# A decoder on one core: self-attention with narrow reciprocals, statistics and weights prepared for the next stage, biases added on VectorE

### What is the reference?

```python
x = x + _L0_attn_ref(_layernorm(x), ...)      # state-space mixer
x = x + _L0_xattn_ref(_layernorm(x), ctx, ctx, mask, ...)
x = x + _L0_ffn_ref(_layernorm(x), ...)       # per-token int8 activations, int8 weight
x = x + _L1_attn_ref(_layernorm(x), ...)      # causal self-attention, 32 heads of 16
x = x + _L1_xattn_ref(_layernorm(x), ctx, mask, ...)  # 32 query heads, 8 key heads of 128
x = x + _L1_ffn_ref(_layernorm(x), ...)       # int4 weight plus a delta, bias
```

```python
scores = einsum('bqhd,bkhd->bhqk', rope(q), rope(k)) * scale
probs = softmax(where(causal, scores, min))
out = einsum('bhqk,bkhd->bqhd', probs, v).reshape(b, s, d) @ wo
...
return einsum('bsi,oi->bso', xq, w_dq) + bias          # L0_ffn
return einsum('bsi,oi->bso', x, W + delta_weight) + bias  # L1_ffn
```

### Which lines change?

The sums are inverted at 32 columns, and a copy spreads the inverse to 512. ScalarE takes v before the exponentials of the second group. Self-attention gathers the row statistics of the next norm as rows are finished, and GpSimd makes the factors at its end. The query weight and the first key and value weights of the next stage are loaded within self-attention, and the four pieces of the query weight are turned and split in its last four steps; cross-attention shares its rows between ScalarE and VectorE. VectorE adds the biases in both linear layers.

```diff
 class RowStatistics:
+    def gather(self, b):
+        _, B, D = self.X.shape
+        row, x = self.part(self.stats, b, 6), self.part(self.X[:].rearrange("p b d -> p (b d)"), b, D)
+        self.nc.vector.bn_stats(row, x).then_inc(self.stats_done, 1)
+    def mean(self, dve, b):
+        dve.wait_ge(self.stats_done, b + 1)
+        self.nc.vector.bn_aggr(self.held.mv[:, b, :], self.stats[:, 6 * b:6 * b + 6]).then_inc(self.mv_done, 1)
+    def factor(self, pool, first, last=None):
+        end = first + 1 if last is None else last + 1
+        rstd = self.held.rstd[:, first:end]
+        pool.wait_ge(self.mv_done, end)
+        self.nc.gpsimd.tensor_scalar(rstd, self.held.mv[:, first:end, 1], 1.0, LN_EPS, ALU.mult, ALU.add).then_inc(self.pow_done, 1)
+        ...
+        self.nc.gpsimd.tensor_tensor(rstd, rstd, power, ALU.pow).then_inc(self.rstd_done, 1)
...
 def quantised_linear
-                pool.wait_ge(s_in, 16 * N_IN)
-                for b in range(B):
-                    pool.wait_ge(norm.rows_done if layer == 1 else s_plain, b + 1)
-                    nc.gpsimd.tensor_tensor(X[:, b, :], X[:, b, :], bias[:], ALU.add).then_inc(s_sum, 1)
+                def add_bias(b):
+                    if b == 0:
+                        dve.wait_ge(s_in, 16 * N_IN)
+                    dve.wait_ge(norm.rows_done if layer == 1 else s_plain, b + 1)
+                    nc.vector.tensor_tensor(X[:, b, :], X[:, b, :], bias[:], ALU.add).then_inc(s_sum, 1)
...
+                        if b >= 3:
+                            add_bias(b - 3)
                         if b >= 4:
                             add_scaled(b - 4)
                     for b in range(B - 4, B):
+                        if b + 1 < B:
+                            add_bias(b + 1)
                         add_scaled(b)
...
                     for b in range(B):
                         norm.low(dve, b)
+                    for b in range(B):
+                        add_bias(b)
...
 def cross_attention
-        norm = TokenNorm(..., stats=qk[:, GD:GD + 6 * B], known=layer == 0, shared=layer == 0)
+        norm = TokenNorm(..., known=True, shared=True)
-        made = KT if layer == 0 else 0
+        made = KT
-                    load_qkv(sp, 0)
-                if layer == 1:
-                    sp.wait_ge(s_read, KT)
...
-                if layer == 0:
-                    norm.even_rows_and_highs(act)
-                else:
-                    norm.high(act)
+                norm.even_rows_and_highs(act)
...
-                    norm.factors(pool)
...
                 if layer == 1:
-                    norm.statistics(dve)
+                    norm.shift_rows(dve)
                     split_weights(first_pieces)
                 if layer == 0:
                     norm.shift_rows(dve)
-                    norm.odd_rows(dve)
-                else:
-                    norm.rows(dve)
+                norm.odd_rows(dve)
...
 def self_attention
-        spread = [raw[0][:, i, :].rearrange("p (i k) -> p i k", k=P) for i in range(2)]
+        spread = [sb(f"sa_spread{i}", [P, HT // 2, P]) for i in range(2)]
-        total, inv = sb("sa_total", [P, H]), sb("sa_inv", [P, D])
+        total, inv = (sb("sa_" + n, [P, H]) for n in ("total", "inv"))
+        inv_wide = sb("sa_inv_wide", [P, D])
...
+        NEXT = [(B - 1, 2), (B - 1, 3), (B, 0), (B, 1)]
...
+                sp.wait_ge(s_wlo, 3)
+                sp.dma_start(raw[0][:], t["L1_xattn_Wq"][0:D, :].rearrange("(g p) k -> p g k", p=P)).then_inc(s_next, 16)
+                for j, name in enumerate(("Wk", "Wv")):
+                    sp.dma_start(held.raw_kv[:, j], t["L1_xattn_" + name][0:P, :]).then_inc(s_next, 16)
...
                 run_steps(pool, step)
+                row_statistics.factor(pool, 0, B - 2)
+                row_statistics.factor(pool, B - 1)
...
+                def turn_next_weight(m, bank):
+                    if m == 0:
+                        pe.wait_ge(s_next, 48)
+                        pe.wait_ge(s_free, B)
+                        pe.wait_ge(s_v, B)
+                    if m >= 2:
+                        pe.wait_ge(s_next_lo, m - 1)
+                    for g in range(KT):
+                        last = nc.tensor.transpose(bank[:, g * P:(g + 1) * P], raw[0][:, g, m * P:(m + 1) * P], ident[:])
+                    last.then_inc(s_next_T, 1)
...
+                def take_next_weight(m, bank):
+                    if m == 0:
+                        act.wait_ge(s_proj, 2 * B)
+                    act.wait_ge(s_next_T, m + 1)
+                    nc.scalar.activation(held.wide_hi[:, m], bank, ACT.Copy).then_inc(s_next_hi, 1)
...
+                    if c == 1 and has(b):
+                        take_v(b)
                     if has(n, N):
                         exponentials(n, b, c)
-                    if c == 1 and has(b):
-                        take_v(b)
...
-                    nc.vector.reciprocal(inv[:].rearrange("p (h d) -> p h d", d=DH), over(total[:], 2, DH)).then_inc(s_inv, 1)
+                    nc.vector.reciprocal(inv[:], total[:]).then_inc(s_inv, 1)
+                    dve.wait_ge(s_inv, b + 1)
+                    nc.vector.tensor_copy(inv_wide[:].rearrange("p (h d) -> p h d", d=DH), over(inv[:], 2, DH)).then_inc(s_wide, 1)
...
+                def split_next_weight(m, bank):
+                    dve.wait_ge(s_next_hi, m + 1)
+                    nc.vector.tensor_tensor(held.wide_lo[:, m], bank, held.wide_hi[:, m].bitcast(F32), ALU.subtract).then_inc(s_next_lo, 1)
...
                     if c == 3 and has(b - 1):
                         add_output(b - 1)
+                        dve.wait_ge(s_added, b)
+                        row_statistics.gather(b - 1)
+                    if c == 3 and isinstance(b, int) and b == B - 1:
+                        for row in range(B - 1):
+                            row_statistics.mean(dve, row)
+                    if c == 3 and isinstance(b, int) and b == B:
+                        row_statistics.mean(dve, B - 1)
```

More of the change, by code:

```diff
@@ L72, in __init__, with part @@
         self.nc, self.X, self.held, self.stats = nc, X, held, stats
+        self.factors = 0
         self.stats_done, self.mv_done, self.pow_done, self.rstd_done = (sem(tag + n) for n in ("stats", "mv", "rpow", "rstd"))
+    def part(self, ap, b, n):
+        return ap[:, b * n:(b + 1) * n] if isinstance(b, int) else ap[:, bass.ds(b * n, n)]
     def take(self, dve, b):
-        row = self.stats[:, 6 * b:6 * b + 6]
-        self.nc.vector.bn_stats(row, self.X[:, b, :]).then_inc(self.stats_done, 1)
-        dve.wait_ge(self.stats_done, b + 1)
[L80 to L88, removed]
+        self.gather(b)
+        self.mean(dve, b)
+    def gather(self, b):
[3 more added lines that the diff above has]
+    def mean(self, dve, b):
+        dve.wait_ge(self.stats_done, b + 1)
+        self.nc.vector.bn_aggr(self.held.mv[:, b, :], self.stats[:, 6 * b:6 * b + 6]).then_inc(self.mv_done, 1)
[4 more added lines that the diff above has]
+        self.nc.gpsimd.tensor_scalar(rstd, self.held.mv[:, first:end, 1], 1.0, LN_EPS, ALU.mult, ALU.add).then_inc(self.pow_done, 1)
+        self.factors = self.factors + 1
+        pool.wait_ge(self.pow_done, self.factors)
+        power = self.held.power[:].to_broadcast([P, end - first]) if last is not None else self.held.power[:]
+        self.nc.gpsimd.tensor_tensor(rstd, rstd, power, ALU.pow).then_inc(self.rstd_done, 1)
 class Grid:
@@ L578, in cross_attention @@
         qk = sb(tag + "qk", [P, QK])
-        norm = TokenNorm(nc, X, ident, held, q_hi, q_lo, sb, sem, tag + "ln_", stats=qk[:, GD:GD + 6 * B], known=layer == 0, shared=layer == 0)
+        norm = TokenNorm(nc, X, ident, held, q_hi, q_lo, sb, sem, tag + "ln_", known=True, shared=True)
         wq_hi, wq_lo = ([first, sb(tag + n, [P, KT, GD], F32R)]
@@ L796, in turn_weights @@
                         if m < NQKV:
-                            pe.wait_ge(s_raw_qkv, h * 48 + 48)
+                            if s is not None:
+                                pe.wait_ge(s_raw_qkv, h * 48)
                         else:
                             pe.wait_ge(s_raw_o, h * 16 + 16)
-                        if s is None and m >= 2:
-                            pe.wait_ge(s_wlo, m - 1)
+                        if s is None and m >= made + 2:
+                            pe.wait_ge(s_wlo, m - made - 1)
                         for j, src in enumerate(piece(m, buffer)[2]):
@@ L1225, in self_attention, with next_weight @@
         N_IN = 4
-        s_of_four = sem("sa_sof_four")
+        s_of_four, s_wide = (sem("sa_s" + n) for n in ("of_four", "wide"))
+        row_statistics = RowStatistics(nc, X, held, sb("sa_row_stats", [P, B * 6]), sem, "sa_row_")
+        s_next, s_next_T, s_next_hi, s_next_lo = (sem("sa_s" + n) for n in ("next", "next_T", "next_hi", "next_lo"))
+        def next_weight(b, c):
+            if isinstance(b, int) and (b, c) in NEXT:
+                m = NEXT.index((b, c))
```

(28 more changed lines are left out.)

### Where does the old version spend its time?

How to read it: one execution, slowest core, us unless ns; L and a number is a source line. 1 busy time by engine, 2 the same in 40 slices (tenths; PEclk the granted TensorE clock), 3 DMA queues, 4 the chain that set the end, 5 groups by cost and what they waited for, 6 DMA issues and landing times. The chain is left out here.

```text
span 3426.3 us, 60072 instructions
## 1 busy us (share of the span) xinstructions
PE 3190.1 (93%) x20043; PEld 2666.8 (78%) x20043; DVE 2356.8 (69%) x4175; ACT 1963.1 (57%) x4195; POOL 847.3 (25%) x963
## 2 busy tenths in 40 slices
PE   6999999999999999999889999997688799999995
PEld 5788878888887888888778888885455588888884
DVE  7567676666766666676767767778677566666675
ACT  5676767677666776767644444443476444444441
POOL 0222222312223221222433333323110122222221
PEclk9999999999999999999999999998899899999998
DMA  2211111011111101111111111100100100101001
GB/s 80 71 32 43 41 41 34 27 41 37 41 40 41 35 26 44 40 40 41 46 58 32 32 37 45 31 17 4 51 1 0 52 32 32 37 28 42 32 1 47
DMA packets 112672, 124.19 MB, mean 36 GB/s; under 512 B 10513, under 2 KB 68258, under 8 KB 112370
## 3 DMA queue, kind: packets, MB, share of 16 engines
q1 hardware_dynamic: 112370, 120.30, 11.6%
HBM read 113.98 MB, written 6.29 MB: 35 GB/s over the span
## 5 line engine op out<-in xcount | busy, mean ns | idle before, releaser
L2295 DVE SCALAR_TENSOR_TENSOR mb_conv<-mb_padded,mb_conv_w,mb_conv 128x512 f32<-128x512 f32 x480 | 359.7, 751 | 98.5 <-ACT mb_conv L2134 57.5
L298 PE MATMUL mb_ps_x<-held_ctx_hi,held_wide_hi 128*128 128x256 f32 x1024 | 302.4, 295 | 11.5 <-ACT mb_gate L2164 11.5
L1829 POOL TENSOR_TENSOR mb_hid<-mb_hid,mb_dt 128x512 f32<-128x512 f32 x128 | 133.1, 1045 | 643.7 <-ACT mb_hid L2155 643.7
L299 PE MATMUL mb_ps_x<-held_ctx_lo,held_wide_hi 128*128 128x256 f32 x1024 | 290.1, 283 | 0.0
L300 PE MATMUL mb_ps_x<-held_ctx_hi,held_wide_lo 128*128 128x256 f32 x1024 | 289.8, 283 | 0.0
L298 PE MATMUL mb_ps_x<-held_ctx_hi,mb_wx_hi 128*128 128x512 f32 x640 | 267.9, 419 | 4.3 <-PEq L145 4.2
L921 ACT ACTIVATE xa_probs<-xa_masked,xa_softmax 128x128 f32<-128x128 f32 x512 | 199.8, 391 | 124.5 <-DVE xa_softmax L1098 124.5
L914 ACT ACTIVATE xa_o_hi<-xa_ps_o 128x512 fp32r<-128x512 f32 x128 | 76.6, 598 | 313.8 <-PE xa_ps_o L300 313.7
L300 PE MATMUL mb_ps_x<-held_ctx_hi,mb_wx_lo 128*128 128x512 f32 x640 | 254.4, 397 | 0.0
L299 PE MATMUL mb_ps_x<-held_ctx_lo,mb_wx_hi 128*128 128x512 f32 x640 | 254.1, 397 | 0.0
L1840 POOL TENSOR_TENSOR mb_squares<-mb_squares 128x256 f32<-128x256 f32 x128 | 123.2, 962 | 514.0 <-ACT mb_squares L2185 513.9
(11 more groups left out here) (416 smaller groups left out, 9433.0 us busy)
## 6 DMA issues: line engine op xcount, KB each, us to landing
held_raw_a<-L_attn_in_proj_w SPq DMA_DIRECT2D x144, 256.0 KB, 2.7
held_raw_kv<-L_attn_out_proj_w SPq DMA_DIRECT2D x64, 256.0 KB, 3.1
held_raw_a<-L_xattn_wq SPq DMA_DIRECT2D x8, 1024.0 KB, 5.4
held_raw_a<-L_xattn_wo SPq DMA_DIRECT2D x8, 1024.0 KB, 5.1
held_raw_a<-L_xattn_Wq SPq DMA_DIRECT2D x8, 1024.0 KB, 5.5
held_raw_a<-L_xattn_Wo SPq DMA_DIRECT2D x8, 1024.0 KB, 5.3
mb_segment<-mb_sum_rows SPq DMA_DIRECT2D x256, 8.0 KB
mb_segment<-mb_sum_cols SPq DMA_DIRECT2D x256, 8.0 KB
```

Of the source, the lines that this page charges most:

```text
L298: nc.tensor.matmul(dst, a_hi, b_hi, start=first, stop=False)
L299: nc.tensor.matmul(dst, a_hi, b_lo, start=False, stop=False)
L1829: nc.gpsimd.tensor_tensor(rows, rows, over(dt[:, b, heads_of], 2, PH), ALU.mult).then_inc(s_hdt, 1)
L2295: nc.vector.scalar_tensor_tensor(out=conv[:, part, :], in0=padded[:, part, j:j + P], scalar=taps[j], in1=conv[:, part, :], op0=ALU.mult, o ...
```

### How long did it take before?

| what | value |
|---|---|
| time, median of 3 | 3429.84 us |
| profiled execution, its own time | 3428.06 us |
| span of the profile | 3426.3 us |
| PE (TensorE) busy | 3190.1 us (93%) |
| DVE (VectorE) busy | 2356.8 us (69%) |
| ACT (ScalarE) busy | 1963.1 us (57%) |
| POOL (GpSimd) busy | 847.3 us (25%) |
| self-attention, 2500 to 2550 us: PE, DVE, ACT busy | 43.78, 37.55, 34.82 of 50 us |
| granted TensorE clock there | 1.00 of full speed |
| boundary, 2650 to 2700 us: PE, DVE busy; clock | 30.25, 28.21 of 50 us; 0.73 |
| end, 3350 to 3426 us: PE, DVE, POOL busy; clock | 40.63, 38.41, 13.31 of 76 us; 0.82 |

### Did it help?

The kernel now needs 0.95% less time.

The changed kernel takes 3397.3 us (median of four runs, 3397.03 to 3400.63), and the kernel before, with one more run beside it, 3429.69 us: 32.4 us less, a ratio of 0.9905 with a 95% interval of 0.9893 to 0.9917. The profiled execution took 3397.12 us with a span of 3395.4 us.

What follows compares the result with a forecast made beforehand. Self-attention was taken as a ring of three engines, TensorE busiest, with the wide reciprocal delaying the next maximum and exponentials. Savings of 17 + 6 + 5 + 2.5 = 30.5 us gave 3399 us, between 3384 and 3412 us.

Steps and rivals of the forecast that it cites:

- four terms: Savings forecast: 17 us in self-attention's blocks, 6 us net at the boundary, 5 us in the last linear layer, 2.5 us in the first.
- the largest: Self-attention: a narrow reciprocal and copy take 2.5 us off the chain in each of eight blocks; 2.1 us counted, 17 us.
- the two of the linear layers: VectorE adding biases instead of GpSimd: last layer saves about 5 us before its weight split, first layer net 2.5 us.
- TensorE's 3 us of idle time: Self-attention: TensorE idles about 3 us in a 26.8 us block, so 2.1 us a block was counted as saved.
- Taking v early: Self-attention: taking v ahead of the exponentials may give a little more; no size given.
- The boundary: Self-attention's last addition to next projection: 20.7 us falls to about 10 us; attention's tail gains about 4.5 us; net 6 us.
- The 4.5 us: Tail of self-attention: cost of four weight turns and, behind the last row, its statistics and GpSimd's factor.
- a handful of places: First linear layer: 0.8 us saved at each of these, less payment for the bias additions, net 2.5 us.
- The feared ways: Strongest way to the other side: TensorE's order, a longer tail and held output banks give 3438 us; slower had chance 0.02.
- The reciprocal's wait: Feared in self-attention: this wait is replaced by TensorE's order of work; no separate size or chance.
- The tail did lengthen: Feared at self-attention's end: four extra weight turns and the final statistics lengthen the tail by 10 us; no separate chance.
- The early bias additions: Feared in the linear layers: these additions on VectorE hold up the first output banks; no separate size or chance.

### Why was the prediction right, and where its steps missed?

The forecast was 3399 us, in 3384 to 3412 us, and 3397.3 us was measured. It was a sum of four terms, and errors in them cancelled: the largest was too big and the two of the linear layers were too small. That the total came within 2 us of the measured time is in good part luck.

**The main cause.** Marks in the traces divide the gain. The stretch from self-attention's first operation to cross-attention's first projection became 17.3 us shorter (287.02 to 269.71 us), and the two linear layers 11.7 us. These are 29.0 us of the 30.9 us by which the last addition comes earlier. Of the first part 11.2 us are the reciprocal's: with the narrow reciprocal and its copy alone the stretch was 275.79 us, and the kernel took 3416.68 us against 3430.72 us. Of the second part 9.7 us came back when GpSimd was kept busy on an unused tile while VectorE still added the biases; that kernel took 3406.82 us, 9.5 us more than the changed kernel.

**The reciprocal was on the path, as forecast, but worth 11.2 and not 17 us.** The forecast took 2.5 us of VectorE work out of each of eight blocks and counted 2.1 us of it. A block is the time from one sequence's addition to X to the next. The work was read nearly right: 3.35 us became 0.34 + 0.43 us, 2.6 us less. (The 0.18 us taken for the narrow reciprocal was that of a tile of 4 columns, not 32.) But with the narrow reciprocal alone the steady block fell from 27.10 to 25.74 us, 1.36 us. The step that failed is taking nearly all of TensorE's 3 us of idle time in a block as room for the saving. These are TensorE's only waits in one block of the kernel before, 2580.35 to 2607.47 us, and the same three groups with the narrow reciprocal alone, 2574.41 to 2600.14 us:

```profile
L1321 PE MATMUL sa_ps_s<-held_raw_a,sa_qkT 64*128 64x512 f32 x16 | 4.5, 641 | 1.3 <-DVE held_raw_a L1490 1.3
L1334 PE MATMUL sa_ps_T<-ident_sb,sa_raw 128*128 128x128 f32 x32 | 4.3, 279 | 0.3 <-ACT sa_inv_T L1429 0.3
L298 PE MATMUL sa_ps_qkv<-sa_w_hi,sa_h_hi 128*128 128x512 f32 x8 | 3.4, 420 | 1.4 <-ACT sa_v L1418 1.4
...
L1322 PE MATMUL sa_ps_s<-held_raw_a,sa_qkT 64*128 64x512 f32 x16 | 4.5, 641 | 0.0
L1335 PE MATMUL sa_ps_T<-ident_sb,sa_raw 128*128 128x128 f32 x32 | 4.3, 279 | 0.3 <-ACT sa_inv_T L1430 0.3
L298 PE MATMUL sa_ps_qkv<-sa_w_hi,sa_h_hi 128*128 128x512 f32 x8 | 3.4, 419 | 1.4 <-ACT sa_v L1419 1.4
```

Only 1.3 of the 3 us stood behind VectorE: the scores need the spread keys, which VectorE makes behind the maximum and so behind the reciprocal. That wait is gone and the block is 1.36 us shorter. The other 1.7 us are waits for ScalarE, which a shorter reciprocal leaves as they are. TensorE is busy for 24.01 of 27.12 us in the block before, and for 23.91 of 25.73 us here. That the gather of statistics could be moved from ahead of the reciprocal with no change in the changed kernel's block (25.51 us) shows that VectorE has slack there.

**Taking v early** gives 0.23 us a steady block, "a little more" as forecast. With the old order the block is 25.74 us, with the new one 25.51 us. But the last two blocks are 1.5 us longer with the new order, so the stretch to the next stage gained only 0.3 us.

**The boundary: the tail was mis-sized.** Forecast were 10.7 us taken from between the last addition and the first projection and 4.5 us added in front, 6 us net. The first is near what the traces show (21.38 to 10.31 us, 11.1 us less). The second is not: beside the kernel with the narrow reciprocal alone the last two blocks grew from 38.17 to 45.91 us, 7.7 us. From the last addition but two to the first projection these two kernels took 59.42 and 56.22 us, 3.2 us net and not 6. That all of the change but the reciprocal was worth 6.1 us over the stretch (17.3 less 11.2) is luck: the other 2.9 us came earlier, 1.7 us before the first addition and 1.2 us in the next five blocks.

With the load and the four weight turns put back in the next stage, the 10.31 us became 22.57 us, so they are worth 12.3 us; and the last two blocks shrank by 7.2 us, a net of 5.2 us. With those weights back, but the row statistics still carried and the rows still shared between ScalarE and VectorE, the passage was no shorter than the 21.38 us before the change: the statistics, which the forecast counted among what leaves it, gained nothing there without the weights. The 4.5 us fit the work alone, four turns (0.66 us each at clock 1.00, 1.12 us at 0.50) with statistics and a factor. But the turns also stand in queues: VectorE idled 2.54 and 3.73 us for high halves that ScalarE made behind eight exponentials. Making the high halves first took 4.6 us off the last block but one and gave 3.4 us back in the last; the pieces are on the path there in both orders. And TensorE ran slowly: behind a wait of 4.79 us its granted clock was 0.50, which is 1.2 GHz, in the stretch from 2650 to 2655 us, and eight turned probabilities took 1.91 us instead of 1.09. The kernel before had such a stretch too (0.50 from 2645 to 2650 us, 1.97 us for the same eight), so the weights alone did not bring it. How the 7.2 us divide between work, queues and clock was not settled.

**The linear layers: the mechanism was right, the sizes too small.** Forecast were 5 us in the last and 2.5 us in the first. Measured are 7.3 and 4.4 us. In the last, the eight normalised rows fell from 9.46 to 3.74 us, 5.7 us. TensorE, which had stood 7.34 us before it turned the second four rows and now stands 1.54 us, turns them in 2.42 and not 3.65 us. So the first product began 6.9 us earlier, counted from the first operation on the weight. In the first layer the forecast spoke of 0.8 us in a handful of places. All eight clamps now take 0.55 us, six of which had taken about 1.4 us; with one scaling (1.49 us, now 0.48) and one instruction of four columns (1.22 us, now 0.15) the held instructions lost 7.1 us. The eight bias additions, 0.6 us each from start to next start, took back about 4.8 us of it, but VectorE's waits for output products fell by 2.1 us.

The cause, GpSimd running beside VectorE, is shown: with GpSimd working on a tile that no one reads, the rows took 8.07 us again, and a VectorE instruction of four columns, 0.15 us by itself, took 0.99 us and ended at 2387.15 us, where GpSimd's third addition ended at 2387.14 us. In the kernel before the same two ended at 2385.44 and 2385.42 us:

```profile
2381.07 4.35 POOL L393 TENSOR_TENSOR X<-X,ql_bias 128x512 f32<-128x512 f32 x3 [2.96 <-DMA ql_bias<-L_ffn_bias]
...
2384.22 1.22 DVE L119 SCALAR_TENSOR_TENSOR held_high<-held_high,held_low 128x4 f32<-128x4 f32 x1
```

By the Trainium skill, "SBUF — State Buffer", section "SBUF: two separate sides", VectorE operations in a two-port mode, or with two SBUF inputs beside a GpSimd operation that reads SBUF, share one port pair with GpSimd under an exclusive lock, and the loser waits for the whole instruction. For this instruction, which has two inputs, the trace agrees: the end times coincide within 0.01 us, and within 0.02 us in the kernel before. In which mode the clamps and the rows ran, no run here shows. Of the 7.3 us in the last layer 5.4 us came back with GpSimd busy (45.94 us, against 40.55 and 47.84 us); its additions were shorter in that run, 1.21 us each and not 1.45.

**The feared ways came in part or not at all.** The reciprocal's wait was replaced in part: with the narrow reciprocal alone VectorE's waits for TensorE's scores grew from 28.6 us in 24 groups to 34.0 us in 25, and of the 2.6 us taken out of VectorE 1.36 us reached the block. The tail did lengthen, by 5.6 us of the 10 us feared, or 7.7 us beside the kernel with the narrow reciprocal alone. The early bias additions held up no output bank: the last six outputs of the last layer are 2.80 us apart before and after. The 3438 us feared stand in the forecast without a sum.

### What carries over to other kernels?

When an instruction is taken out of a ring of engines, ask of the busiest engine what each of its waits ends on: here 2.6 us came out of VectorE and 1.36 us out of the block, since only 1.3 us of TensorE's 3 us of waits ended on VectorE's work. Work moved ahead over a stage boundary was paid for here in the tail, 7.2 us for four turns of 0.66 to 1.12 us and their copies, so price such work by the chain and by the clock that the tail's rows show, not by its busy time. A light GpSimd operation beside VectorE's SBUF operations can cost more than VectorE doing it: eight additions of 0.68 us on VectorE, hidden behind products, replaced 5.7 us of blocking.

### What did the hardware show that was not expected?

- A reciprocal's time grows steeply with its columns: 0.34 us for 128x32 and 3.35 us for 128x512, 6.3 ns a column ((3.35 - 0.34) us over 480), where an addition of two 128x512 tiles takes 0.69 us in all. The wide one read only 32 sums, through a broadcast, and took 3.35 us all the same.
- The widening copy of 512 columns took 0.43 us, less than the 0.69 us allowed for it.
- An instruction of four columns with two inputs can be held by GpSimd as a wide one is: 0.99 us, and 1.22 us in the kernel before, against 0.15 us.
